# Adaptive-norm attention and expert block: residual gates read back by transfer, setup chain split, first stack read in two, order planned anew

## The chip, the cores and the metric
The kernel runs on one core of a Trainium2 chip. The metric is the time on the device in microseconds (us), lower is better. Before, three runs gave a median of 271.73 us (271.09 to 272.75).

## The reference
Eight entries of 256 tokens with 128 channels go through an attention block and an expert block, each with a modulated layer norm ahead and a gated residual behind:

```python
mod = (_silu(L0_c) @ L0_wmod).reshape(8, 6, 1, 128)
sa, ca, ga, sb, cb, gb = (mod[:, i] for i in range(6))
ga, gb = (sign(g) * maximum(abs(g), 0.25) for g in (ga, gb))
h = layernorm(x) * (1 + ca) + sa
x = x + ga * attention(h)   # 16 heads of 8; q, k and v through low-rank weights, causal softmax
h = layernorm(x) * (1 + cb) + sb
x = x + gb * ffn(h)         # router: softmax over 8 experts, the best 2; swiglu of each, and a shared expert
```

Everything is float32. Each expert's up projections are 128x128 twice, its down projection 128x128 once; every token goes through all eight experts and the shared one, and the gates of those not chosen are zero.

## The kernel before
**Entries and stages.** The eight entries are independent and all go through the same stages. For an entry b: the layer norm's statistics (`ln_stats`, VectorE), `inv_std` (GpSimd), `normalize` (ScalarE), two transposes (`transposed`, TensorE) and the modulated hT (ScalarE). TensorE projects hT to q and k (turn "qk") and to v ("v"). q and k are each split into three bfloat16 parts, part 1 and part 2 on ScalarE, part 3 on GpSimd, the rest between them on VectorE; each part goes to memory off the chip (`store`, on the queue of SyncE, called SP), and is read back in another layout (`stack`): k_stack has 72 rows, 9 products of parts times 8 channels, and q_stack likewise, each 16 heads by 256 tokens wide.

**Attention.** `max_unit` (TensorE) computes scores for a group of heads, 12 units for an entry, and `row_max` (VectorE, L669) reduces each. The maxima are split into three bfloat16 parts (`split_max`, GpSimd), transposed ("m_t"), copied to mx_rows (ScalarE) and sent by a transfer issued on ScalarE's queue into three extra rows of q_stack ("m_rows", L598). `exp_unit` computes the scores again with the maximum taken off (12 units, L855 and L860), `exps` exponentiates, `mask` clears the part above the diagonal (GpSimd), `probs_v` multiplies by v, whose columns carry a one to sum up the rows (v_ones), `y_back` transposes back, and `residual` (GpSimd, L453) multiplies by the attention gate and adds to x.

**Experts.** After the second layer norm the router's logits, softmax, ranks and gates are computed for the entry; the gates go to memory and come back broadcast to 128 partitions (`widen`, 2 reads of 512 KB). For each of 9 experts `up` (TensorE, L902), tanh (ScalarE), silu and hidden (VectorE), `gate_hidden` (GpSimd, L445) and `down` (TensorE, L919). `finish` adds the gated sum, and SP sends it out ("send").

**The setup** (ahead of the loops, L782 to L800 on TensorE): c is transposed, silu of it gives the modulation mod from wmod; wuq, wdq, wuk, wdkv, wuv and wo are multiplied to w_qT, w_kT and w_vT. hT of entry 0 needs mod, "qk" needs w_qT and w_kT, "v" needs w_vT; here one wait, on e_setup or w_ready, covers them all. The six reads of the experts' weights stand at the start of SP's queue; x, wmod and wo are read on ScalarE's.

**The residual gates** (L620, L802, L599): VectorE makes g_rows, 8 rows (one for each entry) of 256 gates. They are needed on all 128 partitions. `widen_gates` does it with matmuls: for two entries at a time entry_row, a matrix with ones in one row, times g_rows into one bank of PSUM, which ScalarE copies to res_gates; four rounds. `residual` and `finish` read res_gates.

**The order.** Every engine runs through the same loop over ticks, and at each tick executes what TURN lists for it: for each stage, the tick of each entry, or of each unit of each entry. The order of an engine's instructions is fixed by these ticks, and within a tick by the order of the loops; the ticks are times that a planner worked out, and nothing waits for a tick at run time, only for semaphores. P_FRONT, one bank of PSUM, is shared by the transposes, the projections, the transposed maxima, the logits and the gates; wait_turn makes each user wait for the one before in TURN.

## Time and profile before
| | |
|---|---|
| median of three runs | 271.73 us |
| the profiled execution | 271.32 us, of it the span of the core 269.6 us |
| mean granted TensorE clock | 0.976 |
| TensorE (PE) busy | 240.3 us, 89% of the span |
| VectorE (DVE) busy | 170.4 us, 63% |
| GpSimd (POOL) busy | 164.5 us, 61% |
| ScalarE (ACT) busy | 128.6 us, 48% |
| TensorE in the chain that ended last | 75% |

The busy shares are means over the span. The profile also tells what ended each engine's idle time, the chain of work that ended last followed back from the last instruction, and every instruction in order of time. PEld is TensorE's loading of weights, which overlaps its matmuls; SPq and ACTq are the issues of transfers on the queues of SyncE and ScalarE. The granted clock is the share of 2.4 GHz that TensorE was given; 0.50 is 1.2 GHz.

### The profile page before, as it was taken

The page shows a single profiled execution, that of the slowest core. Times are in us where ns is not written, and L with a number is a line of the kernel's source. Part 1 is how long each engine was busy: PE and PEld are TensorE (multiplying, and loading weights), DVE is VectorE, ACT ScalarE, POOL GpSimd, SP SyncE. Part 2 cuts the span into 40 slices and gives each one's busy share as a digit, 9 for nine tenths or more (in the row PEclk, how much of TensorE's full clock was granted, in tenths as well). Part 3 has the DMA queues.
Part 4 walks back from the last instruction along what each step waited for, and adds up shares of the span by engine and source line. Part 5 has one row for each costly group of instructions (what it writes and reads, how often), then busy time and mean ns, then how long its engine had stood idle before and what let it go on. Part 6 is the DMA issues. An engine that isn't in the chain of part 4 may idle for free.

```text
span 269.6 us, 6081 instructions
## 1 busy us (share of the span) xinstructions
PE 240.3 (89%) x1937; PEld 182.9 (68%) x1947; DVE 170.4 (63%) x460; ACT 128.6 (48%) x294; POOL 164.5 (61%) x329
## 2 busy tenths in 40 slices
PE   1887568869989999999999999999997999998992
PEld 1554245437655766888888778778786887897881
DVE  1361129954854786696788668869767647657651
ACT  2132542134659667454637576476364566242320
POOL 2954332334477449828857786677864887674553
PEclk9999999956999999999999999999999999999997
DMA  5933527465216007522831760121202113030400
GB/s 173 298 63 95 119 77 189 134 136 137 60 49 156 22 1 221 133 49 71 266 79 46 245 130 1 60 72 53 80 4 81 37 65 101 21 139 18 158 22 19
DMA packets 20803, 26.14 MB, mean 97 GB/s; under 512 B 3228, under 2 KB 17444, under 8 KB 19620
## 3 DMA queue, kind: packets, MB, share of 16 engines
q1 hardware_dynamic: 17132, 24.03, 32.6%
q10 hardware_dynamic: 3640, 1.73, 2.5%
q8 instruction: 16, 0.26, 0.4%
q14 instruction: 15, 0.12, 0.1%
HBM read 21.20 MB, written 4.26 MB: 94 GB/s over the span
## 4 chain that ended last, share of the span: by engine, by line
PE 75%; DVE 6%; issue 5%; DMA 4%; ACT 4%; POOL 3%; SPq 0%; POOLq 0%; ACTq 0%; DVEq 0%
PE bank L902 21%; PE bank L919 11%; PE bank L855 5%; PE bank L877 5%; PE bank L840 4%; PE bank L873 4%; DMA q_stack<-mx_rows 3%; PE bank L807 3%; DVE mx L669 3%; PE bank L888 2%; PE bank L957 2%; PE bank L832 2%; PE bank L836 2%; PE bank L860 2%; PE bank L926 2%
## 5 line engine op out<-in xcount | busy, mean ns | idle before, releaser
L669 DVE TENSOR_REDUCE mx<-bank 128x2 f32<-128x512 f32 (+1 forms) x96 | 63.8, 686 | 31.8 <-PE bank L840 15.8
L902 PE MATMUL bank<-h2T,w_up 128*128 128x256 f32 x288 | 75.1, 386 | 1.1 <-DVE hidden L702 1.1
L418 POOL TENSOR_SCALAR_AFFINE_SELECT probs<-probs 128x256 f32<-128x256 f32 (+1 forms) x96 | 45.5, 485 | 33.9 <-ACT probs L527 32.3
L527 ACT ACTIVATE probs<-bank 128x512 f32<-128x512 f32 x96 | 54.5, 595 | 20.5 <-PE bank L855 12.6
L902 PEld LDWEIGHTS bank<-h2T,w_up 128*128 128x128 f32 x288 | 49.4, 190 | 8.1 <-issue 3.8
L445 POOL TENSOR_TENSOR gated<-hidden,gate_wide 128x256 f32<-128x256 f32 x64 | 46.0, 729 | 13.3 <-DVE hidden L702 8.0
L554 ACT ACTIVATE g_tanh<-bank 128x256 f32<-128x256 f32 x72 | 27.3, 381 | 39.2 <-PE bank L902 36.8
L690 DVE SCALAR_TENSOR_TENSOR act_g<-g_tanh,bank 128x256 f32<-128x256 f32 x72 | 29.6, 415 | 15.6 <-ACT g_tanh L554 15.2
L919 PE MATMUL bank<-w_down,gated 128*128 128x128 f32 x256 | 37.5, 278 | 0.6 <-POOL gated L445 0.6
L919 PEld LDWEIGHTS bank<-w_down,gated 128*128 128x128 f32 x256 | 33.8, 191 | 3.1 <-POOL gated L445 1.0
L702 DVE TENSOR_TENSOR hidden<-bank,act_g 128x256 f32<-128x256 f32 x72 | 30.0, 420 | 1.5
L855 PE MATMUL bank<-q_stack,k_stack 75*128 75x256 bf16 x128 | 23.9, 278 | 3.8 <-DMA q_stack<-mx_rows 3.1
L840 PE MATMUL bank<-k_stack,q_stack 72*128 72x256 bf16 x128 | 24.9, 277 | 0.0
L877 PE MATMUL bank<-probs,v_ones 128*32 128x256 f32 x256 | 19.7, 379 | 0.0
L836 PE MATMUL bank<-causal,ident_bf 128*128 128x256 bf16 x64 | 17.9, 280 | 1.0 <-DVE mx L669 0.3
L855 PEld LDWEIGHTS bank<-q_stack,k_stack 75*128 75x128 bf16 x128 | 10.7, 99 | 11.4 <-issue 4.3
L612 DVE BATCH_NORM_STATS2 stats<-x_sb 128x6 f32<-128x128 f32 x32 | 7.7, 282 | 16.6 <-issue 11.5
L475 POOL TENSOR_TENSOR qk_parts_sb<-qk_rest,qk_parts_sb 128x512 bf16<-128x512 f32 x8 | 9.2, 1155 | 14.4 <-ACT qk_parts_sb L547 14.4
L377 POOL TENSOR_TENSOR rstd<-var_eps,neg_half 128x2 f32<-128x2 f32 x16 | 11.4, 714 | 9.5 <-ACT xn L520 8.5
L520 ACT ACTIVATE xn<-x_sb,shift,rstd 128x128 f32<-128x128 f32 x32 | 14.0, 485 | 5.0 <-POOL shift L384 4.0
L840 PEld LDWEIGHTS bank<-k_stack,q_stack 72*128 72x128 bf16 x128 | 12.8, 100 | 3.5
L873 PE MATMUL bank<-probs,v_ones 128*32 128x128 f32 x256 | 13.6, 285 | 1.5 <-DVE y L682 1.3
(130 smaller groups left out, 340.1 us busy)
## 6 DMA issues: line engine op xcount, KB each, us to landing
gate_wide<-gate_rows SPq DMA_DIRECT2D x16, 512.0 KB, 3.7
k_stack<-k_parts SPq DMA_DIRECT2D x8, 576.0 KB
q_stack<-q_parts SPq DMA_DIRECT2D x24, 192.0 KB
q_parts<-qk_parts_sb SPq DMA_DIRECT2D x24, 64.0 KB
k_parts<-qk_parts_sb SPq DMA_DIRECT2D x24, 64.0 KB
x_sb<-in_L_attn_x ACTq DMA_DIRECT2D x4, 256.0 KB, 6.9
w_up<-in_L_ffn_w SPq DMA_DIRECT2D x2, 512.0 KB, 6.1
out<-o_sb SPq DMA_DIRECT2D x8, 128.0 KB, 2.1
```

Source lines behind the costliest of these rows:

```text
L418: g.affine_select(out=v, in_=v, compare_op=ALU.is_ge, fill=0.0, base=0, pattern=[[0, 4 if u % 3 == 2 else 2], [1, 128]], channel_multiplie ...
L445: g.tensor_tensor(gated[:, m % GATED_BUFS, :], hidden[:, (b * X + e + 1) % HID_BUFS, :], gate_wide[:, e, :], ALU.mult).then_inc(S["gate_do ...
L527: a.activation(probs[:, u % 6, :], P_EXP[u % 2][:], ACT.Exp, scale=SCALE).then_inc(S["s2_exp"], 1)
L554: a.activation(g_tanh[:, buf, :], P_UP[buf][:, 0:T], ACT.Tanh, scale=0.5).then_inc(S["tanhed"], 1)
L669: v.tensor_reduce(dst, max_bank(b, u)[0][:].rearrange("p (h k) -> p h k", h=n), AX.X, ALU.max)\
L690: v.scalar_tensor_tensor(act_g[:, buf, :], g_tanh[:, buf, :], 1.0, P_UP[buf][:, 0:T], ALU.add, ALU.mult).then_inc(S["silued"], 1)
L702: v.tensor_tensor(hidden[:, m % HID_BUFS, :], P_UP[m % 2][:, T:2 * T], act_g[:, m % 2, :], ALU.mult)\
L840: last = mm(place[:, j * T:j * T + T], q_stack[0:ROWS, ring(b, h * T + 128, 128)], k_stack[0:ROWS, ring(b, h * T, T)], start=False, stop=( ...
L855: last = mm(P_EXP[u % 2][:, j * T:j * T + T], k_stack[:, ring(b, h * T, 128)], q_stack[:, ring(b, h * T, T)], start=True, stop=True)
L877: last = mm(P_BACK[32 * j:32 * j + 32, 0:T], v_ones[:, b % RING, 0, at_v:at_v + 32], unit[:, (j % 2) * T:(j % 2) * T + T], start=False, st ...
L902: last = mm(P_UP[m % 2][:, w * T:(w + 1) * T], w_up[:, e, w, :], h2T[:, b % 2], start=True, stop=True)
L919: last = mm(P_DOWN[:, i * C:i * C + C], src[:, i * 128:i * 128 + 128], w_down[:, e, :], start=(n == 0 and i == 0), stop=(n == X - 1 and i ...
```

## The change
- `widen_gates`, its copies and entry_row are gone. g_rows is stored to memory once ("g_store"), and SP reads each entry's row back, broadcast to 128 partitions ("g_wide", eight reads), each after the landing of the one before.
- The setup has separate semaphores for c, mod and the value weights. The three steps of the value weights (transpose wo, wuv times woT, wdkv times v_eff) become turns of their own ("wv", "wv_copy") in the bank P_BACK, and only "v" of entry 0 waits for them.
- wmod is the first load of SP's queue; wo, wuv, three quarters of x, router and bias move from ScalarE's queue to SP's behind the small weights. c and the first quarter of x stay. The experts' reads become turns ("experts"): w1, w3 and w2, each with the shared expert's.
- The stack of entry 0 is read in two halves by head (`HALVED`), four transfers each with a semaphore of its own; the max units of every entry run in the order `ORDER`, so that the first six need heads 0 to 7 only.
- `store` has a turn for each part. The zeros and ones of v_ones are written for one ring slot at a time ("pad").
- All of TURN is new, in finer ticks. The first exp unit and the copy of the max rows of each entry stand at these ticks: before, exp 268, 346, 411, 485, 660, 741, 826, 947 and m_rows 254, 332, 346, 460, 582, 703, 808, 929; after, exp 863, 1173, 1532, 2112, 2578, 2980, 3484, 3931 and m_rows 784, 1099, 1478, 2012, 2512, 2926, 3430, 3870.

```diff
+HALVED = (0,)
+ORDER = (0, 1, 4, 5, 6, 7, 2, 3, 8, 9, 10, 11)
...
-    "max": ((159, 162, 164, 167, 170, 174, 177, 181, 188, 193, 194, 202), (220, 222, 225, 227, 231, 234, 238, 241,
-        244, 248, 255, 259), (280, 283, 285, 288, 291, 296, 299, 302, 305, 311, 313, 316), (341, 348, 356, 365,
...
-    "row_max": ((163, 167, 170, 173, 177, 184, 187, 191, 194, 197, 201, 205), (224, 227, 230, 234, 237, 241, 244,
...
-    "exp": ((268, 274, 277, 287, 290, 298, 301, 304, 307, 314, 315, 321), (346, 347, 355, 358, 361, 364, 368, 370,
...
-    "res": (346, 455, 561, 701, 783, 870, 967, 1057),
...
-    "hT": (50, 109, 135, 194, 266, 374, 493, 591),
...
-    "stack": (114, 174, 235, 295, 369, 508, 585, 692),
...
-    "m_t": (251, 329, 343, 459, 579, 701, 806, 925),
-    "m_rows": (254, 332, 346, 460, 582, 703, 808, 929),
...
-    "widen": (458, 578, 685, 825, 933, 1018, 1092, 1161),
...
+    "max": ((499, 517, 534, 547, 560, 573, 620, 638, 655, 668, 680, 693), (838, 848, 856, 868, 881, 895, 909, 923,
+        945, 952, 967, 977), (1195, 1206, 1215, 1238, 1252, 1265, 1299, 1316, 1329, 1348, 1354, 1394), (1463, 1508,
...
+    "row_max": ((522, 539, 553, 566, 580, 594, 643, 660, 673, 687, 701, 714), (852, 866, 880, 893, 907, 921, 934,
...
+    "exp": ((863, 874, 889, 903, 919, 958, 962, 992, 1004, 1023, 1029, 1046), (1173, 1178, 1221, 1225, 1246, 1260,
...
+    "res": (1224, 1571, 2115, 2690, 3014, 3453, 3963, 4351),
...
+    "store": ((275, 304, 331), (459, 479, 503), (688, 757, 789), (1006, 1058, 1085), (1309, 1382, 1409), (1586,
...
+    "experts": ((172, 720, 920),),
+    "g_rows": (164,),
+    "g_abs": (174,),
+    "g_store": (223,),
+    "wv": ((168, 257, 271),),
+    "wv_copy": ((242, 264, 289),),
...
+    "send": (2179, 2449, 3350, 3763, 4028, 4436, 4689, 4984),
...
+    "hT": (207, 364, 504, 806, 1128, 1508, 1701, 2208),
...
+    "stack": (379, 647, 966, 1269, 1525, 1787, 2133, 2668),
...
+    "m_t": (777, 1091, 1472, 2006, 2506, 2913, 3424, 3857),
+    "m_rows": (784, 1099, 1478, 2012, 2512, 2926, 3430, 3870),
...
+    "widen": (1713, 2112, 2507, 3179, 3584, 3940, 4348, 4699),
...
-TICKS = 1239
+TICKS = 4985
...
+            sp.dma_start(wm[:], wmod).then_inc(S["ld_mod"], DMA)
             for dst, src in ((wuq, W_uq), (wdq, W_dq), (wuk, W_uk), (wdkv, W_dkv)):
                 sp.dma_start(dst[:], src).then_inc(S["ld_small"], DMA)
-            sp.dma_start(w_up[:, 0:E, 0, :], w1.rearrange("e d h -> d e h")).then_inc(S["ld_up"], DMA)
-            sp.dma_start(w_up[:, 0:E, 1, :], w3.rearrange("e d h -> d e h")).then_inc(S["ld_up"], DMA)
-            sp.dma_start(w_up[:, E, 0, :], sw1).then_inc(S["ld_up"], DMA)
-            sp.dma_start(w_up[:, E, 1, :], sw3).then_inc(S["ld_up"], DMA)
-            sp.dma_start(w_down[:, 0:E, :], w2.rearrange("e h d -> h e d")).then_inc(S["ld_down"], DMA)
-            sp.dma_start(w_down[:, E, :], sw2).then_inc(S["ld_down"], DMA)
-
+            sp.dma_start(wo[:], W_o).then_inc(S["ld_out"], DMA)
+            sp.dma_start(wuv[:], W_uv).then_inc(S["ld_out"], DMA)
+            for n in range(1, 4):
+                load_x(sp, n)
+            sp.dma_start(router[:], router_w).then_inc(S["ld_route"], DMA)
+            sp.dma_start(bias[:], expert_bias.unsqueeze(0).to_broadcast([128, E])).then_inc(S["ld_route"], DMA)
...
+            def load_experts(n):
+                if n < 2:
+                    sp.dma_start(w_up[:, 0:E, n, :], (w1, w3)[n].rearrange("e d h -> d e h")).then_inc(S["ld_up"], DMA)
+                    sp.dma_start(w_up[:, E, n, :], (sw1, sw3)[n]).then_inc(S["ld_up"], DMA)
+                else:
+                    sp.dma_start(w_down[:, 0:E, :], w2.rearrange("e h d -> h e d")).then_inc(S["ld_down"], DMA)
+                    sp.dma_start(w_down[:, E, :], sw2).then_inc(S["ld_down"], DMA)
+
+            def store(b, i):
+                sp.wait_ge(S[("part1", "part2", "part3")[i]], at(b, 1))
+                sp.dma_start(q_dram[b, :, i], qk_parts[:, 0, i, :]).then_inc(S["qk_stored"], DMA)
+                sp.dma_start(k_dram[b, i].rearrange("d h t -> (d h) t"), qk_parts[:, 1, i, :])\
+                  .then_inc(S["qk_stored"], DMA)
 
             def stack(b):
                 sp.wait_ge(S["qk_stored"], at(b, 6 * DMA, 6 * DMA - 1))
                 wait(sp, S["s2_ready"], (b - RING + 1) * UNITS)
                 wait(sp, S["stacked"], b * 4 * DMA)
-                src = k_dram[b].rearrange("j d h t -> (j d) (h t)")
-                sp.dma_start(k_stack[0:ROWS, ring(b)],
-                             src.unsqueeze(1).to_broadcast([PARTS * HS, PARTS, SPAN]))\
-                  .then_inc(S["stacked"], DMA)
-                for j in range(PARTS):
-                    sp.dma_start(q_stack[24 * j:24 * j + 24, ring(b)],
-                                 q_dram[b].rearrange("d i h t -> (d i) (h t)")).then_inc(S["stacked"], DMA)
+                if b - 1 in HALVED:
+                    sp.wait_ge(S["stacked_late"], (HALVED.index(b - 1) + 1) * 4 * DMA)
+                halves = ("stacked", "stacked_late") if b in HALVED else ("stacked",)
+                n = SPAN // len(halves)
+                for half, stacked in enumerate(halves):
+                    src = k_dram[b].rearrange("j d h t -> (j d) (h t)")[:, half * n:(half + 1) * n]
+                    sp.dma_start(k_stack[0:ROWS, ring(b, half * n, n)],
+                                 src.unsqueeze(1).to_broadcast([PARTS * HS, PARTS, n])).then_inc(S[stacked], DMA)
+                    src = q_dram[b].rearrange("d i h t -> (d i) (h t)")[:, half * n:(half + 1) * n]
+                    for j in range(PARTS):
+                        sp.dma_start(q_stack[24 * j:24 * j + 24, ring(b, half * n, n)], src)\
+                          .then_inc(S[stacked], DMA)
 
...
-                for b, _ in due(t, "store"):
-                    store(b)
+                for b, i in due(t, "store"):
+                    store(b, i)
+                for _ in due(t, "g_store"):
+                    sp.wait_ge(S["g_rows_ready"], 1)
+                    sp.dma_start(res_dram[:], g_rows[:]).then_inc(S["g_stored"], DMA)
+                for _, n in due(t, "experts"):
+                    load_experts(n)
+                for b, _ in due(t, "g_wide"):
+                    sp.wait_ge(S["g_stored"], DMA)
+                    wait(sp, S["g_wide"], b * DMA)
+                    sp.dma_start(res_gates[:, cols(b, 2 * C)], res_dram[b:b + 1, :].to_broadcast([128, 2 * C]))\
+                      .then_inc(S["g_wide"], DMA)
...
-            g.memset(entry_row[:], 1.0).then_inc(S["k_rows"], 1)
...
-                if b < 2:
-                    pool.wait_ge(S["g_saved"], 1 if b == 0 else 4)
+                pool.wait_ge(S["g_wide"], at(b, DMA, DMA - 1))
...
-                if b == 0:
-                    act.wait_ge(S["k_pad"], RING + 1)
+                if b < RING:
+                    act.wait_ge(S["k_pad"], 2 * b + 2)
...
+            dve.wait_ge(S["c_ready"], 1)
+            v.tensor_copy(cT[:], bank[0][:, 0:B]).then_inc(S["cT_saved"], 1)
             dve.wait_ge(S["t_setup"], 1)
-            v.tensor_copy(cT[:], bank[0][:, 0:B]).then_inc(S["cT_saved"], 1)
-            v.tensor_copy(wuqT[:], bank[0][0:32, 128:256])
-            v.tensor_copy(woT[:], bank[0][:, 256:384]).then_inc(S["e_setup"], 1)
-
-            dve.wait_ge(S["ld_x0"], DMA)
-            ln_stats(1, 0)
-            dve.wait_ge(S["t_setup"], 2)
-            v.tensor_copy(w_q[:], bank[1][:, 128:256])
-            v.tensor_copy(v_eff[:], bank[1][0:32, 256:384]).then_inc(S["e_setup"], 1)
+            v.tensor_copy(wuqT[:], bank[1][0:32, 0:128]).then_inc(S["e_setup"], 1)
             dve.wait_ge(S["m_tanh"], 1)
             v.tensor_scalar(c_sig[:], c_tanh[:], 1.0, 0.5, ALU.add, ALU.mult).then_inc(S["m_sig"], 1)
             dve.wait_ge(S["m_sig"], 1)
             v.tensor_tensor(c_silu[:], c_sig[:], cT[:], ALU.mult).then_inc(S["m_silu"], 1)
+            dve.wait_ge(S["ld_x0"], DMA)
+            ln_stats(1, 0)
+            dve.wait_ge(S["t_setup"], 2)
+            v.tensor_copy(w_q[:], bank[2][:, 128:256]).then_inc(S["e_setup"], 1)
             v.tensor_copy(w_qT[:].rearrange("c (d h) -> c d h", d=HS),
-                          bank[1][:, 0:128].rearrange("c (h d) -> c d h", h=NH)).then_inc(S["w_ready"], 1)
+                          bank[2][:, 0:128].rearrange("c (h d) -> c d h", h=NH)).then_inc(S["w_ready"], 1)
             dve.wait_ge(S["t_setup"], 3)
-            v.tensor_copy(k_effT[:], bank[2][0:32, 0:128]).then_inc(S["e_setup"], 1)
-            dve.wait_ge(S["t_setup"], 4)
+            v.tensor_copy(k_effT[:], bank[1][0:32, 128:256]).then_inc(S["e_setup"], 1)
+            dve.wait_ge(S["mod_ready"], 1)
             for n, plus in enumerate((0.0, 1.0, 0.0, 1.0)):
                 last = v.tensor_scalar(mod[:, n], bank[4][:, n * B:n * B + B], plus, None, ALU.add)
-            last.then_inc(S["e_setup"], 1)
-            dve.wait_ge(S["t_setup"], 5)
+            last.then_inc(S["mod_saved"], 1)
+            dve.wait_ge(S["t_setup"], 4)
             v.tensor_copy(w_kT[:].rearrange("c (d h) -> c d h", d=HS),
-                          bank[3][:, 0:128].rearrange("c (h d) -> c d h", h=NH))
-            v.tensor_copy(w_vT[:], bank[3][:, 128:256]).then_inc(S["w_ready"], 1)
+                          bank[3][:, 0:128].rearrange("c (h d) -> c d h", h=NH)).then_inc(S["w_ready"], 1)
+
+            def value_weights(n):
+                dst, src = ((woT[:], P_BACK[:, 0:128]), (v_eff[:], P_BACK[0:32, 128:256]),
+                            (w_vT[:], P_BACK[:, 256:384]))[n]
+                dve.wait_ge(S["wv_step"], n + 1)
+                v.tensor_copy(dst, src).then_inc(S["wv_copied"], 1)
...
-            pe.wait_ge(S["ld_small"], 6 * DMA)
             pe.wait_ge(S["ld_c"], DMA)
-            tr(bank[0][:, 0:B], c_sb[:], ident[0:B, 0:B])
-            tr(bank[0][0:32, 128:256], wuq[:], ident[:])
-            tr(bank[0][:, 256:384], wo[:], ident[:]).then_inc(S["t_setup"], 1)
+            tr(bank[0][:, 0:B], c_sb[:], ident[0:B, 0:B]).then_inc(S["c_ready"], 1)
+            pe.wait_ge(S["ld_small"], 4 * DMA)
+            tr(bank[1][0:32, 0:128], wuq[:], ident[:]).then_inc(S["t_setup"], 1)
             pe.wait_ge(S["e_setup"], 1)
-
-            mm(bank[1][:, 128:256], wuqT[:], wdq[:], start=True, stop=True)
-            mm(bank[1][0:32, 256:384], wuv[:], woT[:], start=True, stop=True)
-            mm(bank[1][:, 0:128], wdq[:], wuqT[:], start=True, stop=True).then_inc(S["t_setup"], 1)
+            mm(bank[2][:, 0:128], wdq[:], wuqT[:], start=True, stop=True)
+            mm(bank[2][:, 128:256], wuqT[:], wdq[:], start=True, stop=True).then_inc(S["t_setup"], 1)
             pe.wait_ge(S["e_setup"], 2)
-            mm(bank[2][0:32, 0:128], wuk[:], w_q[:], start=True, stop=True).then_inc(S["t_setup"], 1)
+            mm(bank[1][0:32, 128:256], wuk[:], w_q[:], start=True, stop=True).then_inc(S["t_setup"], 1)
             pe.wait_ge(S["m_silu"], 1)
             pe.wait_ge(S["ld_mod"], DMA)
             for n, s in enumerate((0, 1, 3, 4)):
                 last = mm(bank[4][:, n * B:n * B + B], wm[:, s * C:(s + 1) * C], c_silu[:], start=True, stop=True)
-            last.then_inc(S["t_setup"], 1)
+            last.then_inc(S["mod_ready"], 1)
             pe.wait_ge(S["e_setup"], 3)
-
-            mm(bank[3][:, 0:128], wdkv[:], k_effT[:], start=True, stop=True)
-            mm(bank[3][:, 128:256], wdkv[:], v_eff[:], start=True, stop=True).then_inc(S["t_setup"], 1)
-
-            def widen_gates(n):
-                pe.wait_ge(S["g_rows_ready"], 1)
-                pe.wait_ge(S["k_rows"], 2)
-                wait(pe, S["g_saved"], n)
-                for j in range(2):
-                    last = mm(bank[5][:, j * 2 * C:(j + 1) * 2 * C], entry_row[:, 2 * n + j, :],
-                              g_rows[:], start=True, stop=True)
-                last.then_inc(S["g_wide"], 1)
+            mm(bank[3][:, 0:128], wdkv[:], k_effT[:], start=True, stop=True).then_inc(S["t_setup"], 1)
+
+            def value_weights(n):
+                if n == 0:
+                    pe.wait_ge(S["ld_out"], 2 * DMA)
+                    last = tr(P_BACK[:, 0:128], wo[:], ident[:])
+                else:
+                    pe.wait_ge(S["wv_copied"], n)
+                    if n == 1:
+                        last = mm(P_BACK[0:32, 128:256], wuv[:], woT[:], start=True, stop=True)
+                    else:
+                        last = mm(P_BACK[:, 256:384], wdkv[:], v_eff[:], start=True, stop=True)
+                last.then_inc(S["wv_step"], 1)
 
...
+                if u == UNITS // 2 and b in HALVED:
+                    pe.wait_ge(S["stacked_late"], (HALVED.index(b) + 1) * 4 * DMA)
+                u = ORDER[u]
```

## Rows read from the trace of the kernel before

**Rows 1.** Busy time by stage; columns: stretch, length, busy (instructions) by engine, clock, DMA share, GB/s.

```profile
0.00:14.30 14.30, 8.09 (x29) 5.12 (x29) 4.31 (x21) 2.39 (x5) 8.80 (x26) 1.00 0.91 235
14.30:28.00 13.70, 11.29 (x24) 6.76 (x24) 4.25 (x13) 3.88 (x8) 5.51 (x10) 1.00 0.33 79
28.00:40.00 12.00, 6.92 (x19) 4.45 (x21) 2.38 (x11) 6.09 (x13) 4.96 (x12) 1.00 0.38 87
40.00:54.00 14.00, 11.97 (x87) 7.19 (x85) 13.12 (x27) 3.09 (x7) 3.87 (x10) 1.00 0.63 161
54.00:66.00 12.00, 9.13 (x47) 6.26 (x47) 5.21 (x10) 4.20 (x9) 5.29 (x13) 0.57 0.57 134
66.00:80.00 14.00, 12.45 (x149) 8.41 (x147) 9.85 (x23) 8.52 (x18) 8.32 (x18) 1.00 0.29 66
80.00:240.00 160.00, 156.84 (x1455) 124.37 (x1459) 115.41 (x318) 93.12 (x218) 111.93 (x220) 1.00 0.30 87
240.00:269.60 29.60, 23.60 (x140) 20.31 (x138) 15.86 (x44) 7.28 (x21) 15.81 (x22) 0.95 0.21 67
```

**Rows 2.** The chain of waits from 0 to 16 us; columns: start, us, what.

```profile
2.16 2.55 DMA wdkv<-in_L_attn_W_dkv
...
4.80 0.24 PE bank L782
...
5.36 0.23 PE bank L784
...
7.01 0.56 PE bank L788 x2
...
8.63 0.18 DVE v_eff L643
8.81 0.58 DVE c_sig L645
...
12.24 0.43 PE bank L800 x2
...
13.62 0.63 PE bank L926 x2
```

**Rows 3.** Groups by line: out<-in, count | busy, mean ns | idle before, its releaser.

```profile
L855 PE MATMUL bank<-q_stack,k_stack 75*128 75x256 bf16 x128 | 23.9, 278 | 3.8 <-DMA q_stack<-mx_rows 3.1 <-ACT probs L527 0.6
...
L807 PE MATMUL bank<-g_rows,entry_row 8*128 8x256 f32 x16 | 8.2, 666 | 1.6 <-ACT res_gates L601 1.6
```

**Rows 4.** The timeline from 14 to 44 us; columns: start, us, instruction [idle before].

```profile
19.56 0.62 ACT L547 ACTIVATE qk_parts_sb<-qk_rest 128x512 bf16<-128x512 f32 x1
...
22.06 0.46 SPq L314 DMA_DIRECT2D k_parts<-qk_parts_sb  x1
...
23.80 0.80 SPq L322 DMA_DIRECT2D k_stack<-k_parts  x1
...
28.36 0.87 ACT L520 ACTIVATE xn<-x_sb,shift,rstd 128x128 f32<-128x128 f32 x2
...
40.43 3.33 DVE L669 TENSOR_REDUCE mx<-bank 128x4 f32<-128x512 f32 x5
```

**Rows 5.** Busy time as in group 1, from 26 to 34 us.

```profile
26.00:32.00 6.00, 3.80 (x9) 2.34 (x10) 0.73 (x4) 2.80 (x6) 1.30 (x4) 1.00 0.75 175
32.00:34.00 2.00, 0.76 (x2) 0.04 (x1) 0.58 (x1) 0.60 (x1) 1.17 (x4) 1.00 0.01 0
```

**Rows 6.** The chain of waits over the whole span.

```profile
55.62 4.76 DMA q_stack<-mx_rows
...
203.70 4.25 DMA q_stack<-mx_rows
```

**Rows 7.** The timeline from 74 to 80 us.

```profile
74.94 0.77 ACTq L598 DMA_DIRECT2D q_stack<-mx_rows  x1
...
77.92 0.34 PEld L855 LDWEIGHTS bank<-q_stack,k_stack 75*128 75x128 bf16 x4
```

**Rows 8.** The timeline from 226 us: the last attention residual.

```profile
232.04 0.73 POOL L453 TENSOR_TENSOR y_gated<-y,res_gates 128x256 f32<-128x256 f32 x1 [1.95 <-DVE y L682]
```

154 lines of the change are left out of this document (69 added, 85 removed), and 94 rows, old and new, of the table TURN.

## The prediction

> **What bounds the kernel now.** I read the busy times of each engine by stage first [rows 1]. From 80 to 240 us TensorE is busy 156.84 of 160 us: there it is the bound, and nothing that the change does to another engine shows. All that TensorE loses lies ahead of that: in the first 40 us it executes little but small setup matmuls, from 40 to 54 us VectorE is busy 13.12 of 14 us with the row maxima, and from 54 to 66 us the granted clock is 0.57 (half speed, 1.2 GHz, for most of it). So what counts is how early the attention of the first entries gets going, and then what the order does with the lead.
>
> Next, the chain of waits through the setup [rows 2]: TensorE starts when wdkv has landed, then TensorE and VectorE alternate until x is transposed at 13.62. Then the groups of the residual gates [rows 3]: 16 matmuls, 8.2 us, on a TensorE that waits 1.6 us for ScalarE's copies. The timeline shows what stands behind them [rows 4]: part 2 of entry 0 starts at 19.56, behind a gate copy; xn of entry 1 at 28.36, behind the fourth; the last part of entry 0 is issued at 22.06, its stack at 23.80, and the first row maximum runs only at 40.43. The stack's transfer is long over by then: the queues are quiet from 32 us on [rows 5]. Between 32 and 39 us entry 0 waits for entries 1 and 2, whose projections stand ahead of it on TensorE and were held back by the gates.
>
> **The unit of the tables.** Each engine executes the order of TURN. Row maxima stand 3 to 4 ticks apart before and 13 to 14 after; one takes 0.67 us (3.33 for 5 in [rows 4]). A tick is thus about 0.20 us before and 0.05 us after, and both tables can be read in microseconds. Before, the first row maximum is due at 163 ticks, 32.6 us, and runs at 40.43: a lag of 7.8. The first exp unit is due at 268, 53.6, and its data are there at 60.38 [rows 6]: 6.8. The last result is due at 1238, 247.6; the span is 269.6, so the lag with the last transfer is 22.0.
>
> **Part by part.**
> Setup. Off the chain to x go the transposes of c and wo (0.24, 0.23), wuv times woT (0.56), v_eff (0.18), c_sig (0.58) and the value weights' product (0.43): 2.2 us [rows 2]. The transpose of wo (0.23) comes back just ahead of x: net 2.0. Against it, wdkv is issued behind wmod, one more issue (about 0.5) and 384 KB ahead of it on SP; I take 0.7 (0.5 to 1.4). x is transposed and hT ready 1.3 us sooner, at 13.0 instead of 14.3 (13.62 and 0.63).
> SP and ScalarE's queue. Eight loads move from ScalarE's queue to SP's (wmod, wo, wuv, three of x, router, bias), at 0.46 us an issue [rows 4] 3.7 us; the six experts' issues leave SP's start. The cover is that SP has nothing to store before 16 us; if it went, the stack would be late by that. Splitting store into three changes what SP does between the parts and no part's price. Stack 0 costs four issues more, 1.8 us, of which the first half feels none.
> Gates. TensorE loses 8.2 us of matmuls, ScalarE four copies; part 2 of entry 0 can follow its rest at 18.4 instead of 19.56, 1.2 us. GpSimd loses making entry_row, and its pads of v_ones are spread out; nothing waits for them. In their place come one store of 8 KB and eight reads of 128 KB on SP; each waits for the landing of the one before, and their places are 5 us or more apart, so what is queued behind them isn't held. The first reader is the residual of entry 0, due at 61 us. Cost: nothing, with 20 us of cover.
> Stack 0. Its issue moves from 23.80 by 1.3 and 1.2 to 21.3. The whole read takes 8.2 us (23.80 to 32.0) [rows 4, 5]. Nothing in the trace shows a half: between 4.1 us (half the bytes) and 8.2 (no gain); I take 6.0, near the middle, since the issues don't shrink. First half there at 27.3, first row maximum at 28.4 instead of 40.43: 12 us earlier. The lag there becomes 28.4 - 26.1 = 2.3, against 7.8: 5.5 us of lag go. The second half lands later than the whole would; the units between cover about 4 us of it.
> The row of rules in the Trainium skill, DMA: Bandwidth & Descriptors, section "Rules for kernel authors", advises to join small transfers and says that disjoint halves serialize. By it the split gains little on the first half and delays the second, and the first row maximum would come near 30.6.
> Max rows. The first exp unit waits for the transfer of the max rows: 4.76 us with a stack under way, 4.25 late in the kernel [rows 6], and at most 3.0 in a quiet stretch (issued 74.94, used 77.92) [rows 7]. The new table leaves 3.95 us where the old left 2.8. With 5 us from the due 39.2 plus lag I put the first exp unit at 47.2, 13.2 us sooner.
> Not all of this is gain. Before it the old order has 24 max units done, the new one 15: nine units are still owed, and at 0.69 us of VectorE each they are 6.2 us. The true lead is 7.0 us.
>
> **The sum.** The new table's last result is due at 4984 ticks, 249.2 us, 1.6 later than the old one's, though its first maximum is due 7.7 sooner: the new order gives the lead back later on, the residual of the last entry being due at 217.6 against 211.4. The lag of the last residual is 232.04 - 211.4 = 20.6 before [rows 8], that of the end 22.0; the latter less 5.5 is 16.5, and 249.2 + 16.5 = 265.7 of span, against 269.6. The profiled execution took 271.32, so 267.4 is the forecast (the median of before is 271.73, 0.4 above the profiled one, within its spread). Its own range is 265 to 270: the half stack from 4.1 to 8.2 moves it by 2 either way.
>
> **The rivals.**
> The whole lead is kept. TensorE is saturated from 80 us on and runs slower than the tables assume (the lag grows from 6.8 to 20.6), so gaps in the new table late on would be filled by work that is behind anyway. Then 7.0 us stay: 264.3. If the stretch at half clock goes too, 12 us at 0.57 hold some 2.5 us more: 261.8. Against it: the new order has its own hole, hardly any TensorE work due from 36 to 42 us, in which the clock can fall.
> The lead is given back whole. From the last residual to the end the old kernel takes 269.6 - 232.04 = 37.6 us, the new table allows 31.6. If that stretch is a chain that cannot shrink, 217.6 + 15.1 (lag 20.6 less 5.5) + 37.6 = 270.3 of span, 272.0: no change. For it: routing, gates, their broadcast and eight products on GpSimd follow each other. Against it: before, TensorE is busy 23.6 of the last 29.6 us, so part of it was work, not chain.
> The change doesn't do what it says: the first half lands with the second, the rest of the order has to wait, and 2 to 3 of the 4 us go: 270.
> Slower: the max rows. The new table leaves, from their copy to the first exp unit, 3.95, 3.7, 2.7, 5.0, 3.3, 2.7, 2.7 and 3.05 us for entries 0 to 7; the old one 2.8, 2.8, 13, 5, 15.6, 7.6, 3.6 and 3.6. With 0.3 for the copy and 4.5 for the landing the shortfalls add up to 11.4 against 6.4. Entry 4's are issued right behind the 1 MB of widen(2), 3 us more. A TensorE that stands still in its saturated stretch loses all of it: 267.4 + 8 = 275.4. It decides where landings reach 4.5 us; at the 3.0 of the quiet stretch it costs 1. For it, one stall of this kind is in the late chain already, at 203.70 [rows 6]; against it, only two of eight transfers are in that chain.
> The Trainium skill, same page, section "Issuing engines are not separate DMA queues", says that transfers of SP and ScalarE interleave on the same 16 engines; by it the max rows do pay for what SP has under way, w3 of the experts ahead of entry 0's and widen(2) ahead of entry 4's.
>
> **Chances.** About 1% (2.7 us) is what a measurement can tell from no change: faster means below 269.0, slower above 274.4. Forecast 0.42, of it 0.10 above 269.0; lead kept 0.25; given back 0.14; half stack without effect 0.06; slower 0.13. Faster 0.32 + 0.25 = 0.57, same 0.10 + 0.20 = 0.30, slower 0.13. The range reaches from the full lead with its clock to just past the case without change: 261.5 to 273.
>
> **What would show it.** Right: hT near 13.0, the stack issued near 21.3, the first row maximum near 28.4, the first exp unit near 47, and from 80 to 240 us a TensorE as busy as before. Wrong at the setup: TensorE's first transpose of wuq after 6 us. Wrong at the stack: a gap on VectorE after six maxima of more than 3 us. Slower if TensorE's waits for the max rows add up to over 6 us (3.1 before [rows 3]). A clock at half speed for longer than 12 us takes 1 to 3 us off the gain.

## The result, and the profile after

The changed kernel takes 280.35 us (median of 4 runs, 278.53 to 283.38) against 271.41 for the kernel before on the same chip: ratio 1.031, 95% interval 1.022 to 1.040. It is **3% slower**; the forecast was 267.4, and 280.35 lies 7 us above the range. The profiled execution took 280.08, its span 278.3. (The ratios leave out executions that ran in a slower state, the medians do not; in four kernels below, gates alone, both waits with the fill, both split, and stack 4 held with widen(2) split, only two executions are left, and the quotients of the medians are 0.997, 0.999, 1.008 and 0.994.)

The first 40 us went as forecast. The timeline of the kernel after:

```profile
21.64 0.81 SPq L360 DMA_DIRECT2D k_stack<-k_parts  x1
...
23.89 0.82 SPq L360 DMA_DIRECT2D k_stack<-k_parts  x1
...
27.52 0.59 PE L862 MATMUL bank<-causal,ident_bf 128*128 128x512 bf16 x1 [0.31 <-DMA q_stack<-q_parts]
...
28.57 0.69 DVE L700 TENSOR_REDUCE mx<-bank 128x4 f32<-128x512 f32 x1 [3.20 <-PE bank L866]
...
41.67 0.87 ACTq L629 DMA_DIRECT2D q_stack<-mx_rows  x1
...
44.36 1.06 PE L992 MATMUL bank<-hT,w_kT 128*128 128x256 f32 x2
45.21 0.63 PE L862 MATMUL bank<-causal,ident_bf 128*128 128x512 bf16 x1
...
47.56 0.63 PE L889 MATMUL bank<-q_stack,k_stack 75*128 75x256 bf16 x2
```

The two stack reads start at 21.64 and 23.89; the first half is there at 27.5, the first row maximum runs at 28.57 against 40.43 before [rows 4], and the first exp unit at 47.56 against 60.38 [rows 6]. What followed stands in the busy time by stage, to be read line by line against [rows 1] (the columns are the same):

```profile
core 0: us, PE busy (x) PEld busy (x) DVE busy (x) ACT busy (x) POOL busy (x), PEclk, DMA share, GB/s
28.00:40.00 12.00, 9.90 (x51) 7.00 (x50) 8.98 (x17) 1.81 (x4) 2.31 (x8) 0.97 0.63 160
40.00:54.00 14.00, 12.04 (x66) 8.12 (x68) 5.22 (x8) 5.48 (x11) 5.13 (x12) 0.50 0.84 207
54.00:66.00 12.00, 10.05 (x90) 6.43 (x83) 4.78 (x12) 6.54 (x14) 6.45 (x15) 0.78 0.20 54
66.00:80.00 14.00, 13.78 (x158) 9.24 (x157) 10.25 (x25) 9.50 (x20) 9.78 (x22) 0.98 0.48 120
80.00:240.00 160.00, 150.43 (x1352) 117.23 (x1354) 114.45 (x301) 83.31 (x198) 102.82 (x202) 0.98 0.30 86
240.00:278.30 38.30, 30.80 (x189) 25.31 (x179) 19.36 (x56) 10.30 (x28) 19.78 (x30) 1.00 0.19 66
```

Two things differ. From 40 to 54 us the granted clock is 0.50, the lower of TensorE's levels (1.2 GHz), where before it was 1.00; within the span, the half clock lasts 27.5 us (39.3 to 56.3, 63.2 to 66.6, 87.0 to 93.9) against 13.1 before. And from 80 to 240 us TensorE is busy 150.43 us instead of 156.84, in what was the saturated stretch. The waits of TensorE (total us, times, longest) name the place:

```profile
PE bank L889 <- DMA q_stack<-mx_rows: 8.1, 3, 5.6
PE bank L1001 <- DVE qk_rest L783: 3.5, 2, 2.0
```

8.1 us in three waits for the max rows, against 3.1 [rows 3]; the longest is 5.6. In the timeline, the two long ones:

```profile
81.00 0.81 SPq L360 DMA_DIRECT2D k_stack<-k_parts  x1
...
81.86 1.64 SPq L364 DMA_DIRECT2D q_stack<-q_parts  x3
...
82.73 0.73 ACTq L629 DMA_DIRECT2D q_stack<-mx_rows  x1
...
90.40 1.01 PE L889 MATMUL bank<-q_stack,k_stack 75*128 75x256 bf16 x4 [5.59 <-DMA q_stack<-mx_rows]
...
142.84 0.83 SPq L374 DMA_DIRECT2D gate_wide<-gate_rows  x2
...
143.91 0.76 ACTq L629 DMA_DIRECT2D q_stack<-mx_rows  x1
...
149.59 0.38 PE L889 MATMUL bank<-q_stack,k_stack 75*128 75x256 bf16 x2 [2.23 <-DMA q_stack<-mx_rows]
```

The 24 KB of max rows of entry 2 are issued 1.7 us after stack 4 (576 KB and 3 x 192 KB, 1.15 MB) and take 7.54 us to land; those of entry 4 follow widen(2) (1 MB) by 1.1 us and take 5.54. The other six take 2.80 to 3.42.

**The account.** The residuals of the entries (the y_gated multiplies on GpSimd) cut each span in three. All numbers are us of the span, from one profiled execution each. The forecast's row is what its own sum implies: its table has the two residuals at 61.2 and 217.6; before, they ran 8.9 and 20.6 us after their ticks, and less the 5.5 us of the sum that is 3.4 and 15.1:

| | first residual | first to last | last to end | span |
|---|---|---|---|---|
| before | 78.1 | 153.9 | 37.6 | 269.6 |
| forecast | 64.6 | 168.1 | 33.0 | 265.7 |
| after | 69.5 | 175.2 | 33.6 | 278.3 |

```profile
69.51 0.72 POOL L496 TENSOR_TENSOR y_gated<-y,res_gates 128x256 f32<-128x256 f32 x1
...
244.68 0.72 POOL L496 TENSOR_TENSOR y_gated<-y,res_gates 128x256 f32<-128x256 f32 x1
```

Of the 12.6 us between forecast and result 4.9 were lost before the first residual, 7.1 between first and last, 0.6 in the tail.

### The profile page after: what moved, and what is told of

It reads as the page before. It is cut to its first block, busy times and chain, and to the rows that moved or that the text cites. A ratio compares the mean times of both kernels' runs of the same rounds, so it can differ in the third digit from the quotient of the medians.

```text
span 278.3 us, 6076 instructions
## 1 busy us (share of the span) xinstructions
PE 243.5 (87%) x1931; PEld 183.6 (66%) x1931; DVE 172.3 (62%) x460; ACT 126.0 (45%) x290; POOL 162.5 (58%) x330
## 4 chain that ended last, share of the span: by engine, by line
PE 69%; DMA 9%; issue 6%; DVE 5%; POOL 4%; ACT 3%; SPq 1%; POOLq 0%; ACTq 0%; DVEq 0%
PE bank L936 18%; PE bank L953 9%; DMA q_stack<-mx_rows 6%; PE bank L889 5%; PE bank L911 5%; PE bank L874 5%; PE bank L907 4%; PE bank L862 3%; PE bank L866 3%; PE bank L870 3%; PE bank L894 2%; PE bank L922 2%; PE bank L991 2%; DVE mx L700 2%; PE bank L992 2%
## 5 line engine op out<-in xcount | busy, mean ns | idle before, releaser
L700 DVE TENSOR_REDUCE mx<-bank 128x2 f32<-128x512 f32 (+1 forms) x96 | 64.8, 687 | 36.3 <-PE bank L866 20.9
L936 PE MATMUL bank<-h2T,w_up 128*128 128x256 f32 x288 | 75.9, 388 | 0.9 <-DVE hidden L733 0.8
L462 POOL TENSOR_SCALAR_AFFINE_SELECT probs<-probs 128x256 f32<-128x256 f32 (+1 forms) x96 | 44.9, 485 | 35.3 <-ACT probs L558 32.6
L953 PEld LDWEIGHTS bank<-w_down,gated 128*128 128x128 f32 x256 | 33.1, 191 | 5.9 <-POOL gated L489 4.3
L889 PE MATMUL bank<-q_stack,k_stack 75*128 75x256 bf16 x128 | 24.7, 287 | 8.4 <-DMA q_stack<-mx_rows 8.1
L874 PE MATMUL bank<-k_stack,q_stack 72*128 72x256 bf16 x128 | 27.3, 300 | 0.0
L889 PEld LDWEIGHTS bank<-q_stack,k_stack 75*128 75x128 bf16 x128 | 11.1, 102 | 15.1 <-issue 10.2
L870 PE MATMUL bank<-causal,ident_bf 128*128 128x256 bf16 x64 | 19.3, 302 | 0.7 <-DVE mx L700 0.6
L874 PEld LDWEIGHTS bank<-k_stack,q_stack 72*128 72x128 bf16 x128 | 13.9, 108 | 3.5
L866 PEld LDWEIGHTS bank<-k_stack,q_stack 72*128 72x128 bf16 x128 | 11.5, 110 | 6.8 <-issue 2.8
L862 PE MATMUL bank<-causal,ident_bf 128*128 128x512 bf16 x32 | 14.2, 442 | 0.6 <-DMA q_stack<-q_parts 0.3
L866 PE MATMUL bank<-k_stack,q_stack 72*128 72x128 bf16 x128 | 14.4, 242 | 0.0
```

The costliest lines, as they stand in the source:

```text
L462: g.affine_select(out=v, in_=v, compare_op=ALU.is_ge, fill=0.0, base=0, pattern=[[0, 4 if u % 3 == 2 else 2], [1, 128]], channel_multiplie ...
L700: v.tensor_reduce(dst, max_bank(b, u)[0][:].rearrange("p (h k) -> p h k", h=n), AX.X, ALU.max)\
L866: last = mm(place[:, j * 128:j * 128 + 128], q_stack[0:ROWS, ring(b, h * T, 128)], k_stack[0:ROWS, ring(b, h * T, 128)], start=False, stop ...
L874: last = mm(place[:, j * T:j * T + T], q_stack[0:ROWS, ring(b, h * T + 128, 128)], k_stack[0:ROWS, ring(b, h * T, T)], start=False, stop=( ...
L889: last = mm(P_EXP[u % 2][:, j * T:j * T + T], k_stack[:, ring(b, h * T, 128)], q_stack[:, ring(b, h * T, T)], start=True, stop=True)
L936: last = mm(P_UP[m % 2][:, w * T:(w + 1) * T], w_up[:, e, w, :], h2T[:, b % 2], start=True, stop=True)
```

## The experiments

The theory after the result: the new order puts two small transfers, on which TensorE waits, right behind large ones, and its thin stretch at 35 to 42 us costs the clock. The rivals: the tables themselves give the lead back; the transfers of the gates, or the split stack, do it. A ratio below is to the kernel before, measured in the same series, with its 95% interval.

**Stack 4 behind the max rows, and widen(2) behind the max rows.** One wait each in SP's program, and both together:

```diff
             def stack(b):
+                if b == 4:
+                    sp.wait_ge(S["m_stacked"], 3 * DMA)
...
             def widen(b):
+                if b == 2:
+                    sp.wait_ge(S["m_stacked"], 5 * DMA)
```

> The changed kernel, with one wait more: SP issues the stack of entry 4 only when the max rows of entry 2 have landed. Theory A (the new order sends the max rows of an entry just ahead of its first exp unit and behind a stack or gate read on the same DMA engines; TensorE then stands still, and its clock falls): the landing of entry 2's max rows goes from 7.5 us to about 3, the stall of 5.6 us at 85 us goes, and with it a stretch at half clock; 280.4 us becomes 272 to 275. Rival B (the lag comes from the half clock of the first attention stretch, 40 to 56 us, and the stall only uses up slack that comes back): 279 to 281. Rival C (the tail is a chain of its own that the order fixed): 278 or more, with the last residual earlier but the time from it to the end longer.

> The changed kernel, with one wait more: SP issues the read of entry 2's gates (1 MB) only when the max rows of entry 4 have landed. Theory A: the landing goes from 5.5 to about 3 us and the stall of 2.2 us at 147 us goes, 278 us. Rivals B and C: no difference, 280 us. Other possibility: the gates of entry 2 come 3 us later and hold up its gated products; then 280 to 282.

> The changed kernel with both waits (stack of entry 4 behind the max rows of entry 2, gate read of entry 2 behind the max rows of entry 4). Theory A: the two add up, 270 to 273 us, and TensorE waits for max rows under 2 us in all instead of 8.1. Rival B: at most 1 us off 280.4. Rival C: 278 or more.

Stack 4 alone: 275.16 us (ratio 1.014, 1.004 to 1.023), 5.2 less than the change and just above the 272 to 275 expected; the wait for the max rows falls to 3.2 us:

```profile
80.68 0.73 ACTq L631 DMA_DIRECT2D q_stack<-mx_rows  x1
...
83.57 0.60 PE L891 MATMUL bank<-q_stack,k_stack 75*128 75x256 bf16 x4 [0.80 <-DMA q_stack<-mx_rows]
```

Landing in 2.75 us with nothing in front, 7.54 with a stack: this term is shown. widen(2) alone: 283.34 (1.044, 1.038 to 1.051), 3.0 *more* than the change (the intervals just overlap) and above every range expected, though the landing fell from 5.54 to 2.79. Both: 271.72 (0.999, 0.994 to 1.003), 8.6 less, as expected.

Not all of the 5.2 and 8.6 us belongs to the stalls. The waits act from 81 us on, yet in these traces the first residual comes at 67.5 (stack 4) and 64.9 (both) instead of 69.5. From the first residual to the last, where the waits act, 175.2 us become 168.5 and 170.6. The wait of widen(2) costs in its own way, here in the kernel with both:

```profile
135.61 0.80 SPq L378 DMA_DIRECT2D gate_wide<-gate_rows  x2
...
139.87 0.72 POOL L493 TENSOR_TENSOR gated<-hidden,gate_wide 128x256 f32<-128x256 f32 x1 [4.57 <-DVE hidden L737]
...
141.23 0.44 PE L911 MATMUL bank<-probs,v_ones 128*32 128x128 f32 x8 [2.67 <-POOL probs L466]
```

The gates arrive late, GpSimd stands 4.57 us before its product, the mask behind it in GpSimd's order is late, and TensorE stands 2.67 us for the probs. The stall has changed its name. (In the kernel with widen(2) alone the same hole drew 6.8 us at half clock after it.)

**The change in the order of before.** All code of the change (gates by transfer, split setup, halved stack 0), but the ticks of before times four; three more variants of it below.

```diff
-HALVED = (0,), TURN and TICKS of the change
+HALVED = (0,), TURN of before x 4, TICKS = 4960
+ 'stack': (456, 696, 940, 1180, 1476, 2032, 2340, 2768),
+ 'm_rows': (1016, 1328, 1384, 1840, 2328, 2812, 3232, 3716),
```

> All that the change does to the code, but with the order of before (its ticks times 4 on the finer grid; only the new turns, store of gates, gate reads, value weights, experts, pads, stand where the new order has them). Theory A (only the order makes it slower, the rest helps): faster than before, 265 to 269 us, since the 8.2 us of widening matmuls are gone ahead of the projections of entry 1. Rival D (reading the gates back, the moved loads or the halved stack cost time of their own): 272 us or more. Rival E (the order of before gives nothing back since its first maximum waits for entries 1 and 2 anyway): 270 to 271.

268.73 us (0.989, 0.986 to 0.993), within the 265 to 269 of theory A: the parts of the change gain 1% when the order is left alone. It is the new order that loses, and the rivals that blame gates or stack for the loss fall. The gain is small because this kernel too has a stall:

```profile
46.13 1.33 SPq L387 DMA_DIRECT2D q_stack<-q_parts  x3
...
48.37 0.87 ACTq L652 DMA_DIRECT2D q_stack<-mx_rows  x1
...
56.78 0.61 PE L912 MATMUL bank<-q_stack,k_stack 75*128 75x256 bf16 x2 [5.72 <-DMA q_stack<-mx_rows]
```

With the faster setup entry 0's max rows are issued at 48.37 instead of 55.62, 3.1 us behind the first read of stack 2, and take 8.37 us; before, they came 6.4 us behind it and took 4.76.

**Stack 2 held back until these max rows have landed**, the same remedy:

```diff
             def stack(b):
+                if b == 2:
+                    sp.wait_ge(S["m_stacked"], 1 * DMA)
```

> The change's code with the order of before (as in e4_oldorder), and one wait more: SP issues the stack of entry 2 only when the max rows of entry 0 have landed. In e4_oldorder these rows were issued 1 us behind that stack, took 8.4 us to land, and TensorE stood still for 5.7 us at 51 us. Theory A (what costs is max rows behind a large transfer): landing about 3 to 4 us, the stall under 1 us, and 268.7 becomes 263 to 266. Rival F (the stack of entry 2 is then late itself, and VectorE's maxima of entry 2 wait in its place): 267 to 270, with a wait for q_stack from q_parts of several us in the trace.

272.26 (1.004, 1.001 to 1.008): worse than without the wait, and above what theory and rival expected, though what the rival named is what came. The max rows land in 2.89, and TensorE stands for the stack instead:

```profile
51.32 0.80 SPq L385 DMA_DIRECT2D k_stack<-k_parts  x1
...
61.81 0.63 PE L891 MATMUL bank<-k_stack,q_stack 72*128 72x128 bf16 x4 [8.82 <-DMA q_stack<-q_parts]
```

**The experts' weights moved to ticks behind those max rows** (w_down; w3 and w_down; all three), with the gates of the first entries:

```diff
- 'experts': ((172, 720, 920),), 'g_wide': (740, 940, 1042, ...
+ 'experts': ((172, 720, 1060),), 'g_wide': (740, 1070, 1080, ...    (first)
+ 'experts': ((172, 1040, 1060),), 'g_wide': (740, 1070, 1080, ...   (second)
+ 'experts': ((1030, 1045, 1060),), 'g_wide': (1070, 1075, 1080, ... (third)
```

> The change's code in the order of before, with w_down and the gates of entries 1 and 2 read after the max rows of entry 0 instead of at 42 to 46 us. If traffic of the experts' weights in front of stack 2 is what makes the max rows of entry 0 land 8.4 us after their issue, stack 2 now starts on idle DMA engines, the landing falls to about 5 us, TensorE's wait from 5.7 to about 2.5 us, and the kernel gains some 2 to 4 us on the old-order kernel: 265 to 267 us. If it is stack 2 alone (768 KB of reads in front), the landing stays at 7 to 8 us and the time at 268 to 269.

> The same, with the second half of w_up moved behind the max rows of entry 0 as well. If queued traffic is the cause, stack 1 and the parts of entry 2 land earlier too, stack 2 is issued about 2 us earlier (43 us), the max rows land in about 3.5 us, TensorE waits under 1.5 us and the half-clock stretch of 13.7 us shortens by one level: 263.5 to 266 us. If not: 268 to 269. A rival cost: stack 3 meets the moved weights and TensorE waits for q_stack of entry 3 at 64 to 70 us; then no gain, 268 to 270.

> All three reads of the experts' weights and the gates of entries 0 to 2 behind the max rows of entry 0. Nothing else gains over the kernel with two moved, since the DMA engines are not full at 24 to 34 us: expected 263.5 to 267. If 1.7 MB in front of stack 3 is too much, TensorE waits for q_stack of entry 3 by 2 to 5 us and the time is 267 to 271.

269.65, 269.56 and 271.77 (0.991, 0.989, 0.996): no gain over the old order, a miss for the expectations of a gain. Only the first edit brings the weights behind the max rows. In the other two SP, which waits for no tick, issued one pair of the experts' reads (0.58 MB) behind stack 2 but ahead of the max rows; in the second:

```profile
46.28 0.41 SPq L361 DMA_DIRECT2D w_up<-in_L_ffn_w  x1
...
50.13 0.87 ACTq L652 DMA_DIRECT2D q_stack<-mx_rows  x1
```

Their landings of 8.12 and 8.49 us therefore have 1.7 MB in front and tell little. The first is the clean test: nothing of the experts is under way, and the max rows still take 9.28 us. Its expectation counted 768 KB for the stack; it is 1.15 MB, and that is enough. With all three moved, a second half-clock stretch of 10.2 us opened at 74 us.

**Stack 2 in two halves, the second issued behind the max rows:**

```diff
-HALVED = (0,)
+HALVED = (0, 2)
...
                 for half, stacked in enumerate(halves):
+                    if b == 2 and half == 1:
+                        sp.wait_ge(S["m_stacked"], 1 * DMA)
```

> The change's code in the order of before, with the stack of entry 2 read in two halves as well and its second half issued only when the max rows of entry 0 have landed. If the reads of stack 2 alone (1.15 MB) make those max rows late, the half in front costs only half: landing 4 to 5.5 us instead of 8.4, TensorE's wait 1 to 3 us instead of 5.7, and the second half lands at about 58 us, before the units that need it: 264.5 to 267.5 us. If the stack as a whole is what entry 2 waits for (as where its reads were held back entirely), TensorE waits for q_stack<-q_parts at 57 to 62 us by as much as it gained: 268 to 270.5.

268.09 us (0.984, 0.975 to 0.992).

```profile
49.34 0.87 ACTq L654 DMA_DIRECT2D q_stack<-mx_rows  x1
...
52.64 0.79 SPq L385 DMA_DIRECT2D k_stack<-k_parts  x1
52.67 0.51 PE L914 MATMUL bank<-q_stack,k_stack 75*128 75x256 bf16 x2 [1.40 <-DMA q_stack<-mx_rows]
```

The time is in the range of the rival (the stack as a whole is waited for), but that is not what happened: landing 3.28, wait 1.40, and a wait for the stack of 0.42 us at most. The first exp unit runs 4.1 us sooner than in the old-order kernel, the first residual 1.5, the end 0.3: a wait of 1.70 us for ScalarE's probs at 62.6 us is new, and where the rest goes was not followed further. The intervals of the two overlap.

**The parts alone.** The change with stack 0 whole, and the kernel before with nothing but the gates by transfer:

```diff
-HALVED = (0,)
+HALVED = ()
```

```diff
-    "g_wide": ((60, 71, 80, 91),),
-    "g_save": ((66, 77, 87, 97),),
+    "g_store": (60,),
+    "g_wide": (185, 235, 260, 307, 332, 371, 394, 433),
...
-                for _, n in due(t, "g_wide"):
-                    widen_gates(n)
```

> The changed kernel with the stack of entry 0 read whole (four transfers, one semaphore), all else as changed. Theory of the prediction (the first half lands in 6.0 us, the second late, and the end of the maxima does not move): the first row maximum at 31 instead of 28.6, its last one within 1 us of before, and the total 280 to 281. Rival I (halving delays the second half and all behind it, the later stacks too): 277 to 279.

> The kernel before with one part of the change alone: residual gates stored once and read back for each entry, no widening matmuls, no copies on ScalarE; loads, setup, whole stacks and order as before. Theory: the projections of entries 1 and 2 come 7 to 8 us sooner, the first row maximum at 33 us (its stack's landing) instead of 40.4; max rows of entry 0 then meet the stack of entry 2 or not as in the old order (4.8 us); 264 to 268. Rival J (what was waited for comes back as a longer landing of the max rows, as in e4_oldorder): 268 to 270. Rival D (reading back costs time): 271 or more.

Whole: 282.08 (1.039, 1.034 to 1.044), 1.7 slower than the change, with overlapping intervals. TensorE's first max matmul that waits for the stack comes at 30.84 after 3.80 us, against 27.52 after 0.31 halved: 3.3 us at the stack, 1.9 us at the last row maximum of entry 0, nothing of them seen at the first residual (68.4 against 69.5). Gates alone: 270.36 (0.989, 0.980 to 0.997), by its ratio as much as the old-order kernel with all parts, but from two executions, and by the medians 0.997. Rival J is what came: the max rows, 3.8 us behind stack 2, take 8.36 us instead of 4.76, with all the experts' weights long read, and TensorE waits 6.54 us for them. The new order is not needed for this stall, nor the halved stack or the moved loads.

**The clock.** 17 small matmuls, of which nobody reads the result, in TensorE's idle places from 35 to 42 us; once with both waits, once in the change as it is:

```diff
+TURN["fill"] = (tuple(range(702, 744, 7)) + (770, 773, 776) + (786, 789) + (812, 815, 818) + (828, 831, 834),)
...
+            def fill():
+                pe.wait_ge(S["g_rows_ready"], 1)
+                mm(P_DOWN[:], ident_bf[:], causal[:].rearrange("p h k -> p (h k)"), start=True, stop=True)
```

> The kernel with the new order and both waits (e3_both, 271.7 us), with 17 filler matmuls more (128 x 512 bfloat16 into the bank of the down projections, which nothing reads): 6 ahead of v of entry 2, 3 ahead of the transposed maxima of entry 0, 2, 3 and 3 further to the first maxima of entry 1. Theory B (the hole in TensorE's work from 36 to 42 us lets the clock fall, and that costs): granted clock 1.0 up to 50 us at least, half clock under 10 us in all, 268 to 270. Rival G (the clock costs nothing there, as VectorE and the max rows set the pace): 271 to 273. Rival H (fillers are in the way of the chain to the first exp unit): 273 to 275.

> The change as it is, with nothing but 17 small matmuls more on TensorE, whose result nobody reads, placed in its idle places between 35 and 42 us. If the half clock from 39 to 56 us is a part of the loss of its own, the granted clock stays at 1.00 there, the first residual comes at 64 to 66 us instead of 69.5, and the time is 276 to 279. If what the clock costs early is waited off again behind stack 4 and widen(2), the first residual comes sooner and the time stays at 279.5 to 281.

With both waits 270.93 (0.989, 0.982 to 0.996) against 271.72 without the fill, above the 268 to 270 expected; the change alone 277.13 (1.021, 1.016 to 1.026) against 280.35, within the 276 to 279 expected. The two intervals overlap in each pair. The stretches from 35 to 47 us, of the change and then of the change with the fill:

```profile
35.00:39.00 4.00, 2.15 (x16) 1.26 (x13) 3.84 (x7) 0.00 (x0) 0.30 (x1) 1.00 0.85 211
39.00:43.00 4.00, 2.16 (x7) 1.36 (x7) 0.10 (x1) 1.64 (x4) 2.41 (x6) 0.53 0.95 245
43.00:47.00 4.00, 3.63 (x15) 2.56 (x16) 0.69 (x1) 0.99 (x3) 1.16 (x3) 0.50 0.87 234
```

```profile
35.00:39.00 4.00, 3.13 (x19) 1.58 (x18) 3.40 (x6) 0.56 (x1) 0.79 (x3) 1.00 0.82 185
39.00:43.00 4.00, 3.45 (x18) 1.68 (x17) 0.00 (x0) 2.07 (x6) 1.98 (x6) 1.00 0.99 241
43.00:47.00 4.00, 3.71 (x35) 2.49 (x32) 2.60 (x5) 1.14 (x3) 1.51 (x4) 1.00 0.84 225
```

At 1.00 TensorE executes 35 matmuls from 43 to 47 us instead of 15. The first residual comes at 63.5 instead of 69.5. In the three kernels with the fill it comes at 63.2 to 63.5, in the six traces of the new order with stack 0 halved and no fill at 64.9 to 69.5: that much is shown. By the end 3.5 of the 6 us are left. The stall behind stack 4 stands as before (5.91 us), and 0.4 us are lost between the first residual and the last; the other 2 us are lost in the tail, where this trace has 3.4 us at half clock (262.4 to 265.8) that the change's does not have.

**Both remedies without their holes.** First stack 4 and widen(2) both split around the max rows, then stack 4 held back whole and only widen(2) split, then the latter with the fill:

```diff
                 for half, stacked in enumerate(halves):        (first; HALVED = (0, 4))
+                    if b == 4 and half == 1:
+                        sp.wait_ge(S["m_stacked"], 3 * DMA)
...
             def stack(b):                                      (second, third)
+                if b == 4:
+                    sp.wait_ge(S["m_stacked"], 3 * DMA)
...
                 for n, loaded in enumerate(("gate_low", "gate_high")):   (all)
+                    if b == 2 and n == 1:
+                        sp.wait_ge(S["m_stacked"], 5 * DMA)
```

> The change in its own order, with the stack of entry 4 read in two halves and the second issued when the max rows of entry 2 have landed, and with the second half of widen(2) issued when the max rows of entry 4 have landed. Holding back the whole of both gave 271.7 us, with a new gap of 2.7 us on TensorE at 141 us behind GpSimd, whose gates came late. If that gap is what keeps the kernel in its own order from the old-order kernel (268.7), the first half of the gates is there in time, the gap goes, the max rows of entries 2 and 4 land in 4 to 5 us with waits of under 2 us each, and the time is 268.5 to 271. If the tables themselves give the lead back, it stays at 271 to 273.

> The change in its own order; all of stack 4 waits for the max rows of entry 2, and of widen(2) only the second half waits for those of entry 4. The two kernels before it each had one hole left: 2.7 us at 141 us with 3.4 us at half clock, or 2.3 us at 83 us with 6.8 us at half clock. If these holes are why the changed order keeps nothing of its lead, neither is left here and the time is 267.5 to 270. If the tables give the lead back by themselves, 271 to 273.

> The same with the 17 idle matmuls between 35 and 42 us. The fill took 3.2 us off the changed kernel (280.35 to 277.1), where it was spent ahead of two stalls. If that is independent of the stalls: 264.5 to 267, the best of all. If a lead of the first 80 us is given back by the tables once no stall swallows it: within 1 us of the kernel without the fill.

The first: 273.49 (0.999, 0.992 to 1.005), above both ranges expected. The gap at 141 us is gone, but half a stack in front still makes the max rows take 4.23 us; TensorE waits 2.28 us at 83 and 6.8 us at half clock follow. The second: 269.28 (0.979, 0.971 to 0.988), in the range expected, its runs from 264.17 to 270.93, with a mean granted clock of 0.984 in the shortest and 0.957 in the longest. The third, **265.41 us (0.978, 0.973 to 0.982), is faster than the kernel before (271.02 in this series) and than the change**; its runs go from 263.74 to 266.17. By the medians the fill takes 3.9 us off here; by the ratios, 0.978 against 0.979, nothing. Over the three pairs the medians fall by 0.8, 3.2 and 3.9 us, and no pair is clear by itself: that the clock costs time at the end is likely, its size is not shown. From 80 us, the third:

```profile
80.00:240.00 160.00, 157.31 (x1386) 124.08 (x1385) 117.64 (x311) 85.47 (x203) 109.02 (x209) 1.00 0.32 92
240.00:263.50 23.50, 16.67 (x95) 13.31 (x94) 10.75 (x29) 4.54 (x13) 10.63 (x15) 0.96 0.18 57
```

TensorE is busy 157.31 of 160 us, as before the change. The account, with these:

| | first residual | first to last | last to end | span |
|---|---|---|---|---|
| old order, change's code | 74.6 | 153.8 | 37.5 | 265.9 |
| change, fill only | 63.5 | 175.6 | 35.7 | 274.8 |
| change, stack 4 waits | 67.5 | 168.5 | 35.6 | 271.6 |
| change, both wait | 64.9 | 170.6 | 34.0 | 269.5 |
| change, stack 4 waits, widen(2) split | 64.9 | 168.3 | 33.9 | 267.2 |
| the same with the fill | 63.2 | 166.3 | 34.0 | 263.5 |

Against the kernel before the last row is 14.9 sooner at the first residual, 12.4 longer from first to last, 3.6 shorter in the tail. The first-to-last column is the verdict on the tables: they allow 14.2 us more there than the old ones, and the kernel without holes takes 12.4 more. So the tables do give most of the early lead back, as the sum had it; the loss beyond that is the stalls'. Up to 80 us all rows but the first and those with the fill are one program, and their first residuals run from 64.9 to 67.5 (69.5 in the change's own profile): up to 4.6 us of early lead differ from one execution to another, and go with the half clock: 20.5 us of it by 70 us in the change and in the kernel where stack 4 waits, 13.6 where both wait.

## Why the prediction was wrong

- *The step that failed* is the passage from the lead to the end, 22.0 less 5.5, a lag of 16.5 us; it was 29.1. The sum put the landings of the max rows behind large transfers at nothing, and the half clock as well. Of the 12.6 us that it missed (in one trace of each kernel), 4.9 came before the first residual, where the fill alone takes 6 off; 7.1 between the first and the last, where holding stack 4 alone takes 6.7 off.
- *Setup, gates, stack.* Right. hT 13.12 (forecast 13.0), stack issued 21.64 (21.3), first half there 27.5 (27.3; 5.9 us from its issue against the 6.0 taken), first row maximum 28.57 (28.4). No instruction waits for the gates' reads; taking their matmuls away is worth 1.1% by the ratio and 0.3% by the medians. The trace doesn't bear out the 30.6 that the prediction worked out by the Trainium skill, DMA: Bandwidth & Descriptors, section "Rules for kernel authors"; its row is on halves by partition, and the stack is halved by head. The rival of the half stack without effect fell at its place: whole, it lands 3.3 us later. At the end of the kernel the half stack shows no clear gain.
- *The first exp unit*, 47.56 for 47.2, is luck. The forecast let it wait for a landing of 5 us. The landing took 3.42 and was over at 45.09; TensorE was then in the projections of entry 3 and the max units of entry 1, at half clock, and reached the exp unit 2.5 us later. With the clock held by the fill it runs at 45.3 to 45.4. (The tick's 39.2, the lag of 2.3 and a landing of 5 make 46.5; the other 0.7 of the 47.2 has no source.)
- *The sum.* It carried 5.5 us of lag from the first row maximum to the end. Its own number for the first exp unit allowed less: 47.2 against a due 43.2 is a lag of 4.0, and 6.8 before, so 2.8, and 268.4 of span instead of 265.7. The two don't agree. The runs don't decide for the smaller one: the first residual, 8.9 us after its tick before, comes 8.3 after it in the change, and 2.0 to 2.3 with the fill. The "7.7 sooner" of the first maximum is wrong (32.6 and 26.1 us are 6.5 apart), but stands in no sum.
- *The clock.* The hole was seen ("hardly any TensorE work due from 36 to 42 us, in which the clock can fall") but used only as an argument against a rival, at no price; "1 to 3 us" came for over 12 us of half clock. It was 27.5 us within the span. The fill puts the early stretch at 1.4 to 6.3 us at the first residual, and at 0.8 to 3.9 us of the medians.
- *The rival "slower: the max rows"*, given 0.13, is the case that came: its sign (waits above 6 us) was met at 8.1. It is the term that the sum lacked, and it was off itself, in size and in place. It counted 4.5 us for every landing and a single large transfer in front, 3 us; measured are six landings of 2.8 to 3.4, and 5.54 and 7.54. It named widen(2) for entry 4 and missed stack 4 ahead of entry 2. The table has these the other way round, the max rows due at 73.9 and stack 4 at 76.2; but the max rows were sent 8.8 us late (82.73) and the stack only 4.8 (81.00), so they changed places. The clock does not decide that: with the fill the max rows are 2.8 late (76.74), and stack 4, at 75.03, is 1.2 early. The rival priced 275.4, and 280.35 came; the clock's 3.2 us by the medians leave 1.8 unexplained.
- *Against it* stood "only two of eight transfers are in that chain". In the kernel before, landings of 10.4 and 7.76 us (entries 4 and 5, each behind a widen and a stack) were in the trace as well, hidden because its table left 15.6 and 7.6 us there; the bound of 4.76 was taken from the two visible rows.
- *The lead kept or given back.* The tail shrank to 33.6 from 37.6, as forecast (33.0), so it was work, not chain. With the stalls out and nothing else the kernel takes 269.28 (264.17 to 270.93), near the forecast of 267.4; with the fill as well 265.41, near the 264.3 of "the whole lead is kept". So the plan was worth about what the forecast gave it; two waits and a thin stretch ate it. What share of the 3.9 us between 269.28 and 265.41 is the clock's stays open, since the second's runs spread over 6.8 us.
- *The trace agrees with the page's rule*: the Trainium skill, DMA: Bandwidth & Descriptors, section "Issuing engines are not separate DMA queues", that transfers of two issuers interleave on the same 16 engines. The max rows go out on ScalarE's queue, and wait for SP's stack. It was cited for w3 ahead of entry 0's, which took 3.42 here and 4.6 to 5.3 in seven kernels that send them 0.5 to 2.1 us sooner, with no wait of TensorE above 0.61; and for widen(2) ahead of entry 4's (5.54), but not for stack 4 ahead of entry 2's (7.54).

## What to carry to other kernels

Give each small transfer that the bounding engine waits on its own look: what large transfer can be issued within some 4 us ahead of it (the landings of 7.5 us and more here had a stack's first read 0.7 to 3.8 us ahead, or more transfers between), in the order as it will run with its lags, not as the table has it. A remedy that holds back the large transfer needs the same look at who waits for that; splitting it around the small one (for the gates) or holding it whole (for the stack) was decided only by who needed its first half. And a lead that comes from starting sooner can open thin stretches; where the clock falls there, cheap filler work is worth a try. Here it brought the first residual forward by 1.4 to 6.3 us; on the whole time its effect was in the right direction three times and clear in none.

## What was not expected of the hardware

A transfer of 24 KB mostly takes 2.75 to 3 us with no large read shortly ahead of it, and 7.5 to 9.3 behind 1.15 MB whose first read was issued 1.7 to 3.8 us ahead; 6.4 us ahead it takes 4.76. Behind 0.58 MB, half a stack, it took 4.23 and 3.28 us (1.7 and 3.1 us ahead). TensorE fell to 0.50 with no gap above 1.98 us, after 4 us in which it was busy for 2.15; with the fill, busy for 3.13 there and 3.45 in the next 4 us, it kept 1.00. Runs of one program on one core spread with the clock: 264.17 us at a mean granted clock of 0.984, 270.93 at 0.957. That a held early clock makes the runs steadier is not shown: with the fill the shortest and the longest are 0.8, 0.9 and 2.1% apart, and 0.8% in the kernel with only widen(2) held, which has the most half clock of all.
